# A graph-network kernel: each later dense pair of tiles, in sixteen parts, multiplied between gathered groups

## What was changed

Only the first dense pair of a convolution is still multiplied as a whole (`dense_edges`). Each later dense pair is computed during the round before it: its two tiles have 16 parts, and each of the eight gathered tiles of that round takes two of them, one after its first group and one before its last (`dense_part`). The sums stand in two banks of their own (`dense_acc`) until the dense pair's turn comes, when TensorE has no edges to multiply. ACT's queue loads the parts in step with that (`next_parts`, `load_ahead`). Two small uses of the taken banks are moved to other banks (left out below).

```diff
@@ -327,7 +327,7 @@
         q_ps = ctx.enter_context(nc.psum_tensor("q_ps", [P, 2, 512], F32))
         banks = [q_ps[:, 0, :], q_ps[:, 1, :]] + [psum(f"bank_{i}") for i in range(2, 6)]
         out_ps, turn_ps = banks[2:4]
-        small_ps, hist_ps = banks[4:6]
+        small_ps, hist_ps = banks[4], banks[3]
         mix_ps = banks[4:6]
         pair_turn_ps, hidden_turn_ps, pair_mix_ps, hidden_mix_ps = banks[0:4]
 
...
@@ -436,6 +436,12 @@
             def pair(self, back):
                 return self.round_of(back) if self.dense(back) else DENSE_PAIRS + self.round_of(back) * (PER - 1) + self.place(back) - 1
 
+            def first_round(self):
+                return isinstance(self.i, int) and self.i == 0
+
+            def last_round(self):
+                return isinstance(self.i, int) and self.i >= DENSE_PAIRS - 1
+
             def n(self, back):
                 k = self.order(back)
                 return tiles_in(k) if isinstance(k, int) else 2
...
@@ -453,6 +459,14 @@
         def acc(t, f0, f1):
 
             return acc_ps[:, bass.ds(t & 1, 1), f0:f1].rearrange("p a f -> p (a f)")
+
+        def dense_acc(p, i, f0, f1):
+
+            return banks[(0 if p == CONVS - 1 else 4) + i][:, f0:f1]
+
+        def edges_acc(p, w, back, i, f0, f1):
+
+            return dense_acc(p, i, f0, f1) if w.dense(back) else acc(i, f0, f1)
 
         def pair_range(engine, s):
 
...
@@ -886,7 +900,7 @@
                 edges_used(p, w, back, i, last)
                 vec.sem_inc(banks_seen, 1)
                 wait_pair(vec, pair_turned, pair_at(p, w.order(back) - 1))
-                vec.tensor_scalar(pair_rows[:, i, 0:F], acc(i, 0, F), dinv[:, bass.ds(t, 1)], None, ALU.mult).then_inc(sums_read, 1)
+                vec.tensor_scalar(pair_rows[:, i, 0:F], edges_acc(p, w, back, i, 0, F), dinv[:, bass.ds(t, 1)], None, ALU.mult).then_inc(sums_read, 1)
 
             def conv_step(p, w):
 
...
@@ -1026,7 +1040,7 @@
 
                 p, t = CONVS - 1, w.pair(back) * 2 + i
                 edges_used(p, w, back, i, last)
-                vec.scalar_tensor_tensor(out=tile_of(x_sb, t), in0=acc(i, 0, D), scalar=dinv[:, bass.ds(t, 1)],
+                vec.scalar_tensor_tensor(out=tile_of(x_sb, t), in0=edges_acc(p, w, back, i, 0, D), scalar=dinv[:, bass.ds(t, 1)],
                                          in1=tile_of(x_sb, t), op0=ALU.mult, op1=ALU.add).then_inc(sums_read, 1)
 
             def read_sum(p, t, i, last, settle, turned=None):
...
@@ -1485,16 +1499,32 @@
                 for q in range(PART_RING):
                     load_part(p, i * 2, q)
 
+            def next_parts(p, w, k0, k1):
+
+                for k in range(k0, k1):
+                    load_part(p, (w.i + 1) * 2 + k // len(PARTS), k % len(PARTS))
+
             def load_parts(p, w):
 
-                if w.n(0) and w.dense(0):
+                if not w.n(0):
+                    return
+                j = w.place(0)
+                if w.first_round() and j == 0:
                     for q in range(PART_RING, 2 * len(PARTS)):
-                        load_part(p, w.pair(0) * 2 + q // len(PARTS), q % len(PARTS))
-                if w.n(0) and w.place(0) == 1:
-                    if not (isinstance(w.i, int) and w.i == DENSE_PAIRS - 1):
-                        first_parts(p, w.i + 1)
-                    elif p + 1 < CONVS - 1:
+                        load_part(p, q // len(PARTS), q % len(PARTS))
+                elif w.last_round():
+                    if j == 1 and p + 1 < CONVS - 1:
                         first_parts(p + 1, 0)
+                elif j == (1 if w.first_round() else 0):
+                    next_parts(p, w, 0, PART_RING)
+                elif j > 1:
+                    next_parts(p, w, (j - 1) * PART_RING + 2, j * PART_RING)
+
+            def load_ahead(p, w):
+
+                j = w.place(0)
+                if w.n(0) and not w.last_round() and 0 < j < PER - 1:
+                    next_parts(p, w, j * PART_RING, j * PART_RING + 2)
 
             def weigh(p, g):
 
...
@@ -1571,6 +1601,7 @@
                     copy_qkv(p, w.order(y + 2), w.pair(y + 2), n(y + 2))
                 if n(y + 3):
                     exp_own(p, w.order(y + 3), w.pair(y + 3), n(y + 3))
+                load_ahead(p, w)
                 if n(y + 1):
                     copy_xp(p, w.order(y + 1), n(y + 1), turn_ps[:, 0:n(y + 1) * P])
 
...
@@ -1836,10 +1868,27 @@
                                         start=False, stop=k == TILES - 1)
                     ins.then_inc(parts_used, 1)
 
-            def conv_edges(p, t, at, to):
+            def dense_part(p, w, k):
+
+                i, q = k // len(PARTS), k % len(PARTS)
+                d = (w.i + 1) * 2 + i
+                to = dense_acc(p, i, 0, WIDTH[p])
+                if q == 0:
+                    pe.wait_ge(sums_read, sums_at(p, w.i * (PER * 2) + i))
+                    own_row(p, d, to)
+                pe.wait_ge(part_landed[q % PART_RING], part_slot_at(p, d, q))
+                for r in range(PARTS[q]):
+                    m = PART_AT[q] + r
+                    ins = pe.matmul(to, parts(p)[q % PART_RING][:, r * P:(r + 1) * P], rows_in[p][:, m, 0:WIDTH[p]],
+                                    start=False, stop=m == TILES - 1)
+                ins.then_inc(parts_used, 1)
+
+            def conv_edges(p, w, i, at, to):
 
                 first, last, _, _ = at
+                t = w.pair(0) * 2 + i
                 F = WIDTH[p]
+                k = ((w.place(0) - 1) * 2 + i) * 2
                 own_row(p, t, to)
 
                 def group(g, final, u):
...
@@ -1854,18 +1903,24 @@
                         ins.then_inc(masks_used, 1)
 
                 group(first, False, 1)
+                if not w.last_round():
+                    dense_part(p, w, k)
                 with pe.Fori(first + 1, last) as g:
                     group(g, False, 0)
+                if not w.last_round():
+                    dense_part(p, w, k + 1)
                 group(last, True, 0)
 
             def pair_edges(p, w, at, i):
 
-                pe.wait_ge(sums_read, sums_at(p, w.order(0) * 2 + i - 2))
-                t = w.pair(0) * 2 + i
-                if w.dense(0):
-                    dense_edges(p, t, acc(i, 0, WIDTH[p]))
-                else:
-                    conv_edges(p, t, at[i], acc(i, 0, WIDTH[p]))
+                if w.first_round() and w.place(0) < 2:
+                    pe.wait_ge(sums_read, sums_at(p, -1))
+                elif not w.dense(0):
+                    pe.wait_ge(sums_read, sums_at(p, w.order(0) * 2 + i - (4 if w.place(0) == 1 else 2)))
+                if not w.dense(0):
+                    conv_edges(p, w, i, at[i], acc(i, 0, WIDTH[p]))
+                elif w.first_round():
+                    dense_edges(p, i, dense_acc(p, i, 0, WIDTH[p]))
                 if p == 0:
                     count(1, w.order(0) * 2 + i)
 
```

More of the change, by code:

```diff
@@ L279, in build_gnn @@
         ROW_CHUNKS = COLS // ROW_COLS
-        row_banks = [(0, min(4, ROW_CHUNKS), 1), (4, ROW_CHUNKS, 3)][:1 + (ROW_CHUNKS > 4)]
+        row_banks = [(0, min(4, ROW_CHUNKS), 1), (4, ROW_CHUNKS, 2)][:1 + (ROW_CHUNKS > 4)]
         dst_turned = turn_b[0:ROW_COLS, 0:ROW_CHUNKS, :]
@@ L768, in degrees @@
                 vec.wait_ge(prep_pe, 5)
-                vec.tensor_scalar(std_f[:, 0:1], small_ps[:, 200:201], 1.0 / (n_nodes - 1), None, ALU.mult).then_inc(prep, 1)
+                vec.tensor_scalar(std_f[:, 0:1], hist_ps[:, 200:201], 1.0 / (n_nodes - 1), None, ALU.mult).then_inc(prep, 1)
                 ready(n.next())
@@ L2056, in _ @@
                     pe.wait_ge(prep, done["squares"])
-                    pe.matmul(small_ps[:, 200:201], ones[:, :], sq_1[:, :], start=True, stop=True).then_inc(prep_pe, 1)
+                    pe.matmul(hist_ps[:, 200:201], ones[:, :], sq_1[:, :], start=True, stop=True).then_inc(prep_pe, 1)
             for p in range(FIRST_SLOTTED, PASSES):
```

## The program it belongs to

```python
dst = jnp.minimum((6250 * jax.random.uniform(key, (100000,)) ** 2.0).astype(jnp.int32), 99999)

def _gcn_conv(x, W, b, src, dst, norm, n_nodes):
    h = x @ W
    msg = h[src] * norm[:, None]
    out = jax.ops.segment_sum(msg, dst, num_segments=n_nodes)
    return out + b

h = x
for W, b, a, g, beta in layers:            # three of them
    c = _gcn_conv(h, W, b, src, dst, norm, n_nodes)
    c = c * jax.nn.sigmoid(a)
    c = _layernorm(c, g, beta)
    h = jax.nn.elu(c)
return _gcn_conv(h, W3, b3, src, dst, norm, n_nodes)
```

## Baseline

| what | value |
|---|---|
| time, median of 3 runs | 6868.93 us |
| span of the profiled execution (its page gives no other time) | 7769.3 us |
| TensorE matmul, busy | 5074.0 us, 65% |
| VectorE, busy | 3870.5 us, 50% |
| GpSimd, busy | 3374.1 us, 43% |
| mean granted clock of TensorE | 0.790 |
| chain of waits: PE / DVE / another core or an unknown queue / issue | 32 / 21 / 18 / 15% |
| chain, gathered products (L1853) / dense products (L1835) | 8% / 7% |

### Profiler output for the unedited kernel

The page is one execution under the profiler, slowest core; times in us unless marked ns, Lnnn a source line. Parts: engine busy times, 40 slices in busy tenths (PEclk is TensorE's granted clock), DMA queues, the critical chain, the costliest instruction groups (busy, mean ns, idle before and its releaser), DMA issues.

```text
span 7769.3 us, 114136 instructions
## 1 busy us (share of the span) xinstructions
PE 5074.0 (65%) x25317; PEld 3856.9 (50%) x25540; DVE 3870.5 (50%) x10619; ACT 674.0 (9%) x1598; POOL 3374.1 (43%) x3512
## 2 busy tenths in 40 slices
PE   2677556666777767777465655666777655666666
PEld 1122345555566546665454434555555444455555
DVE  8544345552333423333334445566666555566665
ACT  0011000000000000000000100011111200111111
POOL 0000455536443454433655465544444265544442
PEclk9755666677898878998677777788888787878887
DMA  1011322223333333333232243333332243333331
GB/s 43 33 50 66 107 76 76 75 90 105 103 110 106 108 95 94 98 94 107 58 94 80 68 120 113 108 101 97 93 91 88 67 119 110 105 100 97 92 90 52
DMA packets 308014, 695.45 MB, mean 90 GB/s; under 512 B 68843, under 2 KB 118116, under 8 KB 306526
## 3 DMA queue, kind: packets, MB, share of 16 engines
q0 software_dynamic: 146944, 381.90, 17.4%
q10 hardware_dynamic: 94612, 196.31, 7.6%
q1 hardware_dynamic: 66250, 114.82, 5.0%
HBM read 624.93 MB, written 67.83 MB: 89 GB/s over the span
## 4 chain that ended last, share of the span: by engine, by line
PE 32%; DVE 21%; another core or an unknown queue 18%; issue 15%; DVEq 9%; ACT 3%; DMA 2%; ACTq 1%; POOL 0%; SPq 0%; POOLq 0%
PE acc_ps L1853 8%; PE acc_ps L1835 7%; PE acc_ps L1787 4%; PE q_ps L1777 3%; DVE dots L993 2%; DVE masks L808 2%; DVE wide L990 2%; PE bank L1889 2%; DVE even_rows L582 1%; DVE masks L788 1%; DVE msg L1005 1%; DVEq L710 1%; DVEq L466 1%; PE q_ps L1758 1%
## 5 line engine op out<-in xcount | busy, mean ns | idle before, releaser
L1391 POOL DMA_INDIRECT ring<-rows,idx_stage x3360 | 3334.0, 992 | 2995.0 <-issue 1154.7
L1853 PE MATMUL acc_ps<-ring,masks 128*128 x4800 | 1198.4, 411 | 679.4 <-DVE masks L788 558.7
L1853 PEld LDWEIGHTS acc_ps<-ring,masks 128*128 128x128 f32 x4800 | 958.4, 249 | 896.7 <-issue 809.2
L788 DVE SCALAR_TENSOR_TENSOR masks<-dst_f,neg_first,lane 128x256 f32<-128x256 f32 x1200 | 545.7, 483 | 1264.9 <-PE acc_ps L1853 582.1
L1787 PE MATMUL acc_ps<-msg,masks 128*128 x3904 | 692.8, 331 | 730.5 <-DVE msg L1005 602.5
L1787 PEld LDWEIGHTS acc_ps<-msg,masks 128*128 128x128 f32 x3904 | 613.7, 229 | 876.9 <-issue 868.9
L1777 PE MATMUL q_ps<-odd_rows,conv_only 128*128 (+1 forms) x3904 | 694.0, 341 | 405.6 <-DVE conv_only L796 349.0
L1777 PEld LDWEIGHTS q_ps<-odd_rows,conv_only 128*128 128x128 f32 x3904 | 635.3, 249 | 451.7 <-issue 447.9
L1376 POOL COPY idx_stage<-src_idx 128x28 int32 (+1 forms) x126 | 34.0, 270 | 1297.8 <-DVE turn_b L729 810.4
L808 DVE SCALAR_TENSOR_TENSOR masks<-dst_f,neg_first,lane 128x512 f32<-128x512 f32 x488 | 366.4, 751 | 283.6 <-remote 204.1
L796 DVE TENSOR_SCALAR conv_only<-conv_only,node_id 128x512 f32 x488 | 242.3, 497 | 487.1 <-remote 215.5
(11 more groups left out here) (278 smaller groups left out, 6262.3 us busy)
## 6 DMA issues: line engine op xcount, KB each, us to landing
conv_only<-dst_rows SPq DMA_DIRECT2D x394, 256.0 KB
ring<-rows,idx_stage POOLq DMA_INDIRECT x3360
adjacency<-odd_rows ACTq DMA_DIRECT2D x10, 3136.0 KB, 8.9
conv_only<-adjacency ACTq DMA_DIRECT2D x70, 384.0 KB
msg<-adjacency ACTq DMA_DIRECT2D x60, 384.0 KB
wide<-adjacency ACTq DMA_DIRECT2D x60, 384.0 KB
turn_b<-adjacency ACTq DMA_DIRECT2D x60, 384.0 KB
part<-adjacency ACTq DMA_DIRECT2D x30, 448.0 KB
```

Source lines behind the costliest of these rows:

```text
L788: return vec.scalar_tensor_tensor(out=to, in0=dst_f[:, bass.ds(col + 2 * h, 2)].unsqueeze(2).broadcast_to([P, 2, P]), scalar=neg_first[:, ...
L1391: pool.indirect_dma_start(ring[:, j, 0:WIDTH[p]], None, tables[p][:, :], bass.IndirectOffsetOnAxis(ap=idx_stage[:, half, j:j + 1], axis=0) ...
L1853: ins = pe.matmul(to, masks[:, u, j, :], rhs, start=False, stop=final and j == GC - 1)
```

## Timing with the edit

Run time went down by 3.2%.

The changed kernel took 6650.32 us, the median of 4 runs (6635.54 to 6660.38), beside 6871.25 us before: a ratio of 0.9676, 95% interval 0.9664 to 0.9688, so about 221 us less.

A forecast was written before the change was run, and what follows sets the result against it. TensorE's own work was taken to become the bound, GpSimd's gathers leaving room; 17 us a round over sixteen rounds gave about 270 us, 240 us after allowing for the 13% longer profile: 6630 us, range 6490 to 6780.

The forecast's parts named there:

- The sum: Four convolutions: 17 us gained in each of sixteen rounds, about 270 us, scaled for the 13% longer profile to 240 us.
- Wide convolutions: Dense step, wide passes: two thirds of 42 us of products hide; 43 - 14 - 12 leaves 17 us a round.
- The first convolution has the width of the fourth and goes as it: Narrow passes: three quarters of 26 us of products hide; 29 - 7 - 5 = 17 us a round.
- TensorE's products make up the dense step: Later dense steps hold TensorE 48 or 35 us; 42 us wide, 26 us narrow are dense products.
- The strongest way to slower: Gathered tiles: parts delay the masks' release, nothing hides, norm added: 10 us a round, 160 in all, 7010 us; slower 0.08.
- TensorE becomes the bound in the wide convolutions: Convolution rounds after the change: TensorE's own work bounds them, near 120 us of a 160 us round.

The follow-up runs named there:

- the execution before that agrees with the timed ones: The kernel before, run and profiled once more with no edit: 6863.98 us in one run.

## Afterwards

### Why the prediction was right, and where it was not

The prediction was 6630 us, in a range of 6490 to 6780, and the time is 6650 us. The main cause of the gain: a later dense pair held TensorE for 29 to 53 us a step with no group consumed, so in the first three convolutions the ring filled and GpSimd stopped gathering; the change takes products and loads of the pair out of that step and puts them into waits of the gathered tiles. The step fell from 48.3 to 13.7 us in the second convolution, GpSimd's waits for free slots in the four convolutions from 446 to 196 us, and the convolutions from 3128 to 2908 us. The attention layers did not move (2917 and 2921 us).

That the total came so near is in part luck. The sum gave every convolution the same 60 us; measured were 63, 69, 79 and 9. What the wide ones (the second and third) gave beyond their 60 makes up for over half of what the fourth lacked.

- *Wide convolutions: 43 us leave the step, 12 come back as the open norm, a third of 42 us of products is not hidden: 17 us a round.* The mechanism is right and the sum near, but one of its terms is not. The step gave 34.6 us net, where 43 less 12 are 31. With five sixths of the later products left out, 142 us, the changed kernel's second and third convolutions became shorter by 53 and 47 us, so some 35% of them stand open (nearer half, if counted by the 108 us that TensorE's busy time fell at the lower clock of that run). The 12 us for the norm were too much, and taken from the wrong row: the wait of up to 11.9 us was TensorE's wait for VectorE to read the sums out of a bank (L889), not for the norm (L962 before, L976 after); in the execution before that agrees with the timed ones no wait of that kind in this convolution is over 0.8 us. Waits for the norm grew from 11.9 to 41.2 us in the second convolution and from 7.4 to 34.4 us in the third, 7 us for each of the four steps. With 7 in place of 12, and 12 or 13 us of open products, the sum would be some 23 us a round; the gain was 69 and 79 us, 17 and 20 a round. Where the other 3 to 6 us went is not shown. The sum of 17 a round was taken from an execution 13% too long and then scaled to 15, but in the second convolution that execution had the step at 48.1 us against 47.6 (from own row to own row) and needed no scaling.
- *The first convolution has the width of the fourth and goes as it: 17 us a round in both.* This is the step that failed. The first gained 63 us (16 a round), the fourth 9 (2 a round). In the fourth, TensorE was ahead of the gathers already, and its waits ended with the landing of a group. These are its longest waits there, before the change:

```profile
PE acc_ps L1853 <- SPq L1304: 130.1, 41, 4.8
PE acc_ps L1853 <- DVE masks L788: 52.6, 42, 3.4
```

  What decides is how far GpSimd gets during the step. These are its waits for a slot behind the second and fourth of the later dense steps of the first convolution, and behind the first of those of the fourth:

```profile
1212.89 0.94 POOL L1391 DMA_INDIRECT ring<-rows,idx_stage  x1 [13.25 <-DVEq L838]
...
1504.54 1.92 POOL L1391 DMA_INDIRECT ring<-rows,idx_stage  x1 [31.20 <-DVEq L838]
...
3516.02 0.94 POOL L1391 DMA_INDIRECT ring<-rows,idx_stage  x1 [6.61 <-DVEq L838]
```

  In the fourth the later dense steps took 32.0, 28.8, 28.7 and 28.7 us; GpSimd issued 18 or 19 gathers in each, at 1.25 us from start to start and with some waits for landings, and then waited 6.6 and 3.8 us for a slot and hardly at all behind the last two. The step only let the ring fill again. Such a step is nearly free, and taking it away gives next to nothing. In the first convolution the steps took 34.4 to 35.4 us. GpSimd issued 20 and 19 gathers in the first two and then waited 12.7 and 13.3 us; in the last two it found room for 9 and 7 gathers only, and waited 27.4 and 31.2 us. These four waits are 85 of the 109 us that it stood still there, against 20 in the fourth. So the ring was nearly empty ahead of two of the steps (room for five of its seven groups), which were longer than the filling, and over half full ahead of the other two; ahead of these, TensorE's waits had ended with masks. In that convolution waits for masks (97.1 us) and for the counting's one-hots (51.5 us) came before those for landed groups (47.8 us). With a quarter of the gathers left out of the changed kernel, the fourth convolution fell by 78 us, the wide ones by 19 and 23. Nor did the norm come into the open in the first convolution (11.7 us of waits before and after); waits for one-hots did, 51.5 us before and 89.7 after, which the sum did not have.
- *TensorE's products make up the dense step.* That is only the upper of two floors. In the second convolution of the kernel before, TensorE had no wait for a load in its dense steps. But with the later products cut there, the step still took 34.3 of 47.6 us, and the kernel gained 1.9%, not the 4.4% that I expected of it: the parts streamed through four buffers during the step. With their loads cut too it gained another 1.9%, and the step took 23.5 us. Dealing the loads out over the tiles is thus a part of the change that the prediction's sum did not have; in the first convolution, where leaving out 73 us of products gave 17 us and leaving out loads another 33, it is by these cuts the larger part (loads left out with the products kept were not run). In the changed kernel no wait ahead of a dense part of a later pair ended with its load.
- *The strongest way to slower: nothing hides, and the parts delay the masks.* It did not happen, but the place of the parts mattered as this rival supposes. With both parts behind a tile's last group the kernel took 6780 us; its wide convolutions kept 4 and 7 us of their 69 and 79. Between the groups they fill the wait for masks (in the second convolution 88.8 us before, 38.9 after, 84.0 with the parts at the end). In the first convolution the end of the tile did as well (735 against 744 us).
- That TensorE becomes the bound in the wide convolutions is borne out in the main: 636 of 749 us busy. That has a second side. Of the 69 us of the second convolution, 33 are shorter busy time (668.77 to 636.03 us for the same instructions, granted clock 0.91 to 0.93) and 36 are less idle time. How much of the 33 us counts was not separated. In the first convolution busy time fell by 51 us (granted clock 0.69 to 0.74) beside a gain of 63. There busy time hardly sets the time: with five sixths of the later products cut from the changed kernel another 34 us of it went, and the convolution took 741 us instead of 744.

What stays open: 60 us between the old order with products and loads cut and the new order with products cut. The latency of the first load behind the four buffers, 33 us of waits in the second convolution alone, is seen there; whether the new order gives more was not tried. And what the higher clock inside the convolutions gave by itself was not separated either.

The Trainium skill, in "DMA: Bandwidth & Descriptors", section "SWDGE vs HWDGE vs iDMA", says that the descriptors of DMAs issued from GpSimd are computed by its cores in software. The trace is in line with that, though it does not show who computes them: gathers of 512 and of 1024 bytes a row start 1.25 us apart alike, so four columns cost GpSimd 5 us whatever the width. The Trainium skill says on the same page, under "Issuing engines are not separate DMA queues", that DMAs of all issuing engines share the same 16 engines and interleave. That fits the fourth convolution, which, with the later products already cut from the kernel before, fell from 656 to 638 us when the loads of the parts were cut too; no run here separates this sharing from the shorter step.

### What to carry to other kernels

A step in which the consumer of a ring rests is free as long as the room left in the ring when it begins, in the producer's time, covers it. Here a nearly empty ring covered 27 to 30 us: some 19 gathers and waits for landings, less than the 35 us that all 28 gathers take. Count what the producer issues during the step and how long it then waits, and look at what ended the consumer's waits just before it (here 18 to 20 gathers were issued in a step after landings, 7 to 17 after masks alone), before putting a price on the step. A step has a floor for each engine that serves it: before costing it by its products, ask what the loads behind its buffers take. Work moved into another loop hides at the place of a wait, ahead of what is waited for; put down beside the wait it was added in three of the four convolutions here.

### What the runs showed that was not expected

Leaving out 142 us of products in a wide convolution of the kernel before gave 59 us; leaving out 73 us in the narrow ones gave 17 and 2. And a profiled execution can be longer than the timed ones throughout: one execution of the kernel before showed the second attention layer in 1632 us, another in 1451.
